# Vector quads ahead of the first strip, and a first GpSimd sum that is added last

## The chip, the cores and the metric

The kernel runs on one core of a Trainium2 chip. The metric is the device time of one launch in microseconds (us), lower is better. The core has a matrix engine (TensorE, PE in the profile), VectorE (DVE), ScalarE (ACT), GpSimd (POOL) and SyncE (SP), which only issues DMAs here. Each engine works through its own instructions in program order and waits on semaphores for the others.

## The reference, cut to what matters

The network is a recommendation tower: 32 embedding tables are read at 512 rows of ids, two interaction layers follow, and then a small dense network. The kernel's time goes into the second interaction layer.

```python
B, F, D = (512, 32, 32)            # rows, fields, embedding size
for W in filters:                  # two layers of 128 maps
    z = jnp.einsum('bhd,bmd->bhmd', x0, prev)     # every field times every map
    z = z.reshape(b, h * m, d)
    cur = jnp.einsum('bpd,pn->bnd', z, W[0])
    cur = jax.nn.relu(cur)
    prev = cur
    outs.append(cur)
result = jnp.sum(jnp.concatenate(outs, axis=1), axis=-1)
h = relu([result, dense_ctx] @ W_top1 + b_top1); h = relu(h @ W_top2 + b_top2); y = h @ W_top3
```

In layer 2 the sum over field h and map m is written as: for each field h, multiply `prev` by that field's filter (128x128), scale the result by x0 of field h, and add over the 32 fields. The matrix engine does the multiplication; the scaling and the adding of 32 products per output is left to the other engines.

## The kernel before, in words

The 512 rows times 32 embedding dimensions are cut into 32 strips of 512 columns (8 tiles of 64 rows, four strips each). Layer 1 of a strip is four matmuls `layer1` (L642) and one `layer1_far` (L646) into the PSUM tile `ps0`. Its result is split into `cur0_hi` (ScalarE, L383) and `cur0_lo` (VectorE, L525), since layer 2 is computed as three matmuls hi*lo, hi*hi and lo*hi (L652 to L654).

Layer 2 of a strip goes by **quads**: one quad is four fields for one block of 128 columns, three matmuls of 512 output columns. A strip has 4 blocks and 8 quads per block. Half of the quads, those of fields 0 to 15, are taken by ScalarE (PSUM tile `act_sums`, 2 banks); the other half by VectorE (`vec_sums`, 4 banks).

- ScalarE scales each of the four 128-column parts of its quad (L409) into `scaled`. GpSimd adds them: eight quads make a **pair** p (two blocks), and `add_pair` runs three adds of 1024 columns (L256), one of 512 (L259) and one of 256 (L264), which leaves two blocks of 128 columns in `part[p % 2]`. Two gathers of embedding rows (L244) stand before each pair on GpSimd's queue. The n-th add of a pair waits until 2n+2 of its quads are scaled.
- VectorE chains its quads (`chain_quads(g)`, L569): a **group** g is two quads, eight operations `cur1 = vec_sums * xs + cur1`. Four groups belong to a pair. The first operation of each block starts from `part` in place of `cur1`, so group 4p waits on GpSimd for the whole sum of pair p (L566).

The order on TensorE is written out by hand. A step `a` (from -1 to 31) has 16 slots, one **unit** each (unit = 16a + slot). In each unit of step 0 and later, TensorE does one quad for VectorE, then one for ScalarE (two in units 3, 7 and 11, where ScalarE's lead grows from 10 to 13 quads), then a piece of layer 1 for strip a+2 in slots 7, 8, 10 and 11 (`TILE_SLOTS`) and 13 (`FAR_SLOT`). In step -1 there are no quads for VectorE: slots 6 to 15 hold ScalarE's quads 0 to 9, slots 11 to 14 the four layer-1 matmuls of strip 1, slot 15 its far one. Quad i of VectorE may be issued when seven of the eight operations on the group of quad i-4 are done (L668, `freed`); ScalarE's quad j when quad j-2 is scaled (L661).

VectorE's step has eight half-slots m (call x = 8a + m): group x first, then `product(a+2, m)` for m = 0, 1, 2 (the products that layer 1 takes), `far_low` at m = 4, `take_cur0` and the sum for layer 1 at m = 6. ScalarE has beside its quads `copy_four` (L418), `far_high` (L426) and `take_cur0` (L383).

Of the kernel before, what the change touches and what calls it, by code (L numbers as in the profile page):

```python
# [35 lines left out]
ALU = mybir.AluOpType  # L36
# [5 lines left out]
MAPS = 128  # L42
# [6 lines left out]
PER_TILE = DIM // DIMS  # L49
# [3 lines left out]
QUAD = 4  # L53
HALF = 8
SLOTS = 16
LEAD = 13
FIRST_LEAD = 10
LEAD_STEP = 4
WARMING = 8
FIRST_TILE_SLOTS = (11, 12, 13, 14)  # L60
FIRST_FAR_SLOT = 15
FIRST_FAR_HIGH_SLOT = 12
# [2 lines left out]
VEC_BANKS = 4  # L65
# [17 lines left out]
def build_cin_tower(nc: bass.Bass, dense_t, ids, bases, table, w_top1, b_top1, w_top2, b_top2, w_top3,  # L83
# [13 lines left out]
    with ExitStack() as ctx:  # L97
# [6 lines left out]
        def sem(name):  # L104
            return ctx.enter_context(nc.semaphore(name))
# [84 lines left out]
        act_scaled = sem("act_scaled")  # L190
        chained = sem("chained")
        part_added = sem("part_added")
        acc0_done = sem("acc0_done")
        acc1_done = sem("acc1_done")
        pooled0_ready = sem("pooled0_ready")
# [15 lines left out]
        def ahead(unit):  # L211

            if unit < 0:
                return max(0, unit + 1 + FIRST_LEAD)
            return min(UNITS, unit + 1 + min(LEAD, FIRST_LEAD + (unit + 1) // LEAD_STEP))

        def place(unit):

# [21 lines left out]
        @block.gpsimd  # L240
        def _(pool):
            def gather(n):
                t, f = n // JOINED, n % JOINED
                nc.gpsimd.indirect_dma_start(  # L244
                    out=emb[:, t, f, :], out_offset=None, in_=table,
                    in_offset=bass.IndirectOffsetOnAxis(ap=ids_sb[:, t, f:f + 1].bitcast(U32), axis=0),
                ).then_inc(gathered[t], DMA)

            def add_pair(p):
                halves = scaled[:, p % 2]  # L250
                total = halves[:, 0]
                for n in range(1, QUAD):
                    pool.wait_ge(act_scaled, HALF * p + 2 * n + 2)
                    if n > 1:
                        pool.wait_ge(part_added, POOL_STEPS * p + n - 1)
                    nc.gpsimd.tensor_tensor(total, total, halves[:, n], ALU.add).then_inc(part_added, 1)  # L256
                four = total.rearrange("p b (h n) -> p b h n", n=MAPS)
                pool.wait_ge(part_added, POOL_STEPS * p + 3)
                nc.gpsimd.tensor_tensor(total[:, :, 0:2 * MAPS], total[:, :, 0:2 * MAPS],  # L259
                                        total[:, :, 2 * MAPS:4 * MAPS], ALU.add).then_inc(part_added, 1)  # L260
                pool.wait_ge(part_added, POOL_STEPS * p + 4)
                if p >= 2:
                    pool.wait_ge(chained, STTS * (p - 2) + 2)
                nc.gpsimd.tensor_tensor(part[:, p % 2], four[:, :, 0], four[:, :, 1],  # L264
                                        ALU.add).then_inc(part_added, 1)

            pool.wait_ge(ids_ready, 1)
            for n in range(EARLY):
                gather(n)
            done, total = EARLY, TILES * JOINED  # L270
            for p in range(PAIRS):
                for n in range(done, min(done + GATHERS, total)):
                    gather(n)
                done += GATHERS
                add_pair(p)
# [219 lines left out]
        def _(dve):  # L495
# [33 lines left out]
            def add(acc, done, a, sums):  # L529
                into = acc[:, a // PER_TILE % 2, :]  # L530
                if a % PER_TILE == 0:
                    nc.vector.tensor_scalar_max(into, sums, 0.0).then_inc(done, 1)
                else:
                    dve.wait_ge(done, a)
                    nc.vector.scalar_tensor_tensor(out=into, in0=sums, scalar=0.0, in1=into, op0=ALU.max,
                                                   op1=ALU.add).then_inc(done, 1)
# [7 lines left out]
            def sum_dims1(t):  # L544
# [2 lines left out]
                                        in_=acc1[:, t % 2].rearrange("p (e n) -> p n e", n=MAPS),  # L547
                                        op=ALU.add, axis=mybir.AxisListType.X).then_inc(pooled1_t_ready, 1)

            def add1(c):  # L550
                dve.wait_ge(chained, 2 * STTS * (c + 1))
                add(acc1, acc1_done, c, cur1[:, c % 2].rearrange("p e n -> p (e n)"))

            def chain_quads(g):

                for i in range(QUAD):
                    for blk in range(2):
                        unit = 2 * g + blk
                        c, e, q = place(unit)
                        p = unit // HALF  # L560
                        if i == 0:
                            dve.wait_ge(vec_sums_ready, unit + 1)
                        first = q == 0 and i == 0
                        nth = 2 * QUAD * g + 2 * i + blk
                        if first and blk == 0:
                            dve.wait_ge(part_added, POOL_STEPS * (p + 1))  # L566
                        if not first:
                            dve.wait_ge(chained, nth - 1)
                        nc.vector.scalar_tensor_tensor(  # L569
                            out=cur1[:, c % 2, e, :],  # L570
                            in0=vec_sums[:, unit % VEC_BANKS, i * MAPS:(i + 1) * MAPS],
                            scalar=factor(c, QUAD * (QUAD + q) + i, e),
                            in1=part[:, p % 2, blk, :] if first else cur1[:, c % 2, e, :],
                            op0=ALU.mult, op1=ALU.add).then_inc(chained, 1)

            def step(a):
                if a >= 0 and a % PER_TILE == 0:
                    dve.wait_ge(xs_ready, XS_PARTS * (a // PER_TILE + 1))
                for m in range(HALF):
                    if a >= 0:  # L580
                        chain_quads(HALF * a + m)
                    if a + 2 < STRIPS:
                        if m < PIECES:
                            product(a + 2, m)
                        if m == 4:
                            far_low(a + 2)
                        if m == 6:
                            take_cur0(a + 2)
                            add(acc0, acc0_done, a + 2, ps0[:])
                    if m == 3 and a >= 1 and (a + 2) % PER_TILE == 0:  # L590
                        sum_dims0((a + 2) // PER_TILE - 1)
                    if m == 5 and a >= 1:
                        add1(a - 1)
                    if m == 7 and a >= 1 and a % PER_TILE == 0:
                        sum_dims1(a // PER_TILE - 1)
# [33 lines left out]
        def _(pe):  # L629
# [34 lines left out]
            def quad_for_vec(i):  # L664
                c, e, q = place(i)
                if i >= VEC_BANKS:
                    g, blk = divmod(i - VEC_BANKS, 2)
                    pe.wait_ge(chained, 2 * QUAD * g + 2 * (QUAD - 1) + blk + 1)  # L668
                quad(vec_sums[:, i % VEC_BANKS, :], c, e, QUAD + q).then_inc(vec_sums_ready, 1)
# [7 lines left out]
            def step(a):  # L677
                turn = turned_in(a)
                for slot in range(SLOTS):
                    unit = SLOTS * a + slot  # L680
                    if unit >= 0:
                        quad_for_vec(unit)
                    for j in range(ahead(unit - 1), ahead(unit)):
                        quad_for_act(j)
                    if a + 2 < STRIPS:
                        if slot == TURN_SLOT and turn is not None:
                            pe.wait_ge(acc0_done, a + 2)
                            turn_x(turn)
                        tile_slots = TILE_SLOTS if a >= 0 else FIRST_TILE_SLOTS
                        if slot in tile_slots:  # L690
                            if slot == tile_slots[0] and turn is not None:
                                pe.wait_ge(x_copied, turn + 2)
                            layer1(a + 2, tile_slots.index(slot))
                        if slot == (FAR_SLOT if a >= 0 else FIRST_FAR_SLOT):
                            layer1_far(a + 2)
                    if a == STRIPS - 1 and slot in (7, 9, 11):
                        m = (slot - 7) // 2
                        if m == 0:
                            pe.wait_ge(top_in, TOP_DMAS * DMA)
                            pe.wait_ge(pooled0_ready, TILES)  # L700
                            pe.wait_ge(acc0_done, STRIPS)
                        if m < ACT_BANKS:
                            pe.wait_ge(act_scaled, UNITS - ACT_BANKS + m + 1)
                        top_early(m)
# [84 lines left out]
```

## Time and profile before

| | us |
|---|---|
| median of 3 runs | 894.68 |
| lowest, highest | 894.07, 896.2 |
| the profiled execution | 894.5 |
| its span in the trace | 892.7 |
| ScalarE scaling (L409), 2048 operations | 585.0 |
| VectorE chaining (L569), 1920 + 128 operations | 523.1 + 41.3 |
| GpSimd adds of 1024 columns (L256), 192 | 461.0 |

The span is the time from the first to the last instruction of one profiled execution; the device time of that execution has 1.8 us around it. A timeline row gives start, duration, engine, line, operation, what it writes and reads, the shapes, how many instructions were merged into the row, and in brackets how long the engine sat idle before it and what ended that. A matmul is issued about 0.23 us after the one before it, while its own duration (0.39 us) reaches until its result has landed, so rows of TensorE overlap.

### The profile page before, as it was taken

The page shows a single profiled execution, that of the slowest core. Times are in us where ns is not written, and L with a number is a line of the kernel's source. Part 1 is how long each engine was busy: PE and PEld are TensorE (multiplying, and loading weights), DVE is VectorE, ACT ScalarE, POOL GpSimd, SP SyncE. Part 2 cuts the span into 40 slices and gives each one's busy share as a digit, 9 for nine tenths or more (in the row PEclk, how much of TensorE's full clock was granted, in tenths as well). Part 3 has the DMA queues.
Part 4 walks back from the last instruction along what each step waited for, and adds up shares of the span by engine and source line. Part 5 has one row for each costly group of instructions (what it writes and reads, how often), then busy time and mean ns, then how long its engine had stood idle before and what let it go on. Part 6 is the DMA issues. An engine that isn't in the chain of part 4 may idle for free.

```text
span 892.7 us, 13315 instructions
## 1 busy us (share of the span) xinstructions
PE 857.3 (96%) x3468; PEld 647.4 (73%) x3468; DVE 750.6 (84%) x2296; ACT 658.2 (74%) x2199; POOL 722.9 (81%) x452
## 2 busy tenths in 40 slices
PE   0699999999999999999999999999999999999998
PEld 0267777777777777777777777777777777777863
DVE  0457899898988999988999999888988989889882
ACT  2188777787877788777877787777787878777832
POOL 6789888988888888888888888888877777777750
PEclk9999999999999999999999999999999999999999
DMA  7660732015330541207330343306320152200000
GB/s 187 150 155 4 156 71 65 10 29 131 72 71 3 117 92 40 53 4 157 71 70 4 70 95 66 71 4 155 72 60 10 24 131 68 69 1 1 1 1 0
DMA packets 41329, 58.32 MB, mean 65 GB/s; under 512 B 22052, under 2 KB 29572, under 8 KB 37157
## 3 DMA queue, kind: packets, MB, share of 16 engines
q1 hardware_dynamic: 36677, 54.88, 26.7%
q0 software_dynamic: 4096, 2.11, 1.8%
q8 instruction: 27, 0.44, 0.2%
q10 hardware_dynamic: 480, 0.49, 0.2%
q14 instruction: 49, 0.40, 0.2%
HBM read 54.29 MB, written 3.15 MB: 64 GB/s over the span
## 4 chain that ended last, share of the span: by engine, by line
PE 94%; POOL 2%; DMA 1%; DVE 1%; ACT 1%; issue 1%; ACTq 0%; SPq 0%
PE vec_sums L652 13%; PE vec_sums L653 13%; PE act_sums L652 13%; PE vec_sums L654 13%; PE act_sums L654 13%; PE act_sums L653 13%; PE ps L642 12%; POOL emb L244 2%; PE ps L646 1%; PE vec_sums L742 1%; DMA x_shift<-x_rows 1%; DVE cur L569 1%; ACT scaled L409 0%; PE ps L635 0%; DMA emb<-table,ids_sb 0%
## 5 line engine op out<-in xcount | busy, mean ns | idle before, releaser
L409 ACT ACTIVATE scaled<-act_sums,xs 128x128 f32<-128x128 f32 x2048 | 585.0, 369 | 170.8 <-PE act_sums L654 170.1
L569 DVE SCALAR_TENSOR_TENSOR cur<-vec_sums,xs,cur 128x128 f32<-128x128 f32 x1920 | 523.1, 342 | 38.5 <-PE vec_sums L654 37.1
L256 POOL TENSOR_TENSOR scaled<-scaled 128x1024 f32<-128x1024 f32 x192 | 461.0, 2401 | 94.6 <-ACT scaled L409 89.4
L652 PE MATMUL vec_sums<-w_lo,cur_hi 128*128 128x512 f32 x512 | 250.7, 490 | 0.4 <-DVE cur L569 0.4
L652 PE MATMUL act_sums<-w_lo,cur_hi 128*128 128x512 f32 x512 | 201.5, 394 | 2.9 <-DVE cur_lo L525 1.5
L653 PE MATMUL vec_sums<-w_hi,cur_hi 128*128 128x512 f32 x512 | 200.3, 391 | 0.0
L654 PE MATMUL vec_sums<-w_hi,cur_lo 128*128 128x512 f32 x512 | 200.1, 391 | 0.0
L654 PE MATMUL act_sums<-w_hi,cur_lo 128*128 128x512 f32 x512 | 199.8, 390 | 0.0
L653 PE MATMUL act_sums<-w_hi,cur_hi 128*128 128x512 f32 x512 | 199.5, 390 | 0.0
L244 POOL DMA_INDIRECT emb<-table,ids_sb x128 | 124.0, 969 | 34.7 <-issue 25.6
L642 PE MATMUL ps<-z,w 128*128 128x512 f32 x256 | 130.4, 592 | 0.9 <-DVE z L512 0.9
L652 PEld LDWEIGHTS vec_sums<-w_lo,cur_hi 128*128 128x128 f32 x512 | 96.3, 188 | 45.7 <-DVE cur L569 16.6
L653 PEld LDWEIGHTS vec_sums<-w_hi,cur_hi 128*128 128x128 f32 x512 | 96.4, 188 | 44.6 <-issue 29.6
L652 PEld LDWEIGHTS act_sums<-w_lo,cur_hi 128*128 128x128 f32 x512 | 96.1, 188 | 27.5 <-ACT scaled L409 4.0
L653 PEld LDWEIGHTS act_sums<-w_hi,cur_hi 128*128 128x128 f32 x512 | 96.1, 188 | 21.4 <-issue 1.0
L654 PEld LDWEIGHTS vec_sums<-w_hi,cur_lo 128*128 128x128 f32 x512 | 96.1, 188 | 21.4
L654 PEld LDWEIGHTS act_sums<-w_hi,cur_lo 128*128 128x128 f32 x512 | 96.1, 188 | 20.0
L259 POOL TENSOR_TENSOR scaled<-scaled 128x512 f32<-128x512 f32 x64 | 90.5, 1414 | 5.0
L512 DVE TENSOR_TENSOR z<-x_shift,ps_four 128x1024 f32<-128x1024 f32 x64 | 77.4, 1209 | 11.8 <-DMA x_shift<-x_rows 7.3
L569 DVE SCALAR_TENSOR_TENSOR cur<-vec_sums,xs,part 128x128 f32<-128x128 f32 x128 | 41.3, 344 | 29.7 <-PE vec_sums L654 29.0
L642 PEld LDWEIGHTS ps<-z,w 128*128 128x128 f32 x256 | 48.2, 189 | 13.5 <-DVE z L512 2.3
L264 POOL TENSOR_TENSOR part<-scaled 128x256 f32<-128x256 f32 x64 | 47.1, 737 | 5.0
(65 smaller groups left out, 310.4 us busy)
## 6 DMA issues: line engine op xcount, KB each, us to landing
x_shift<-x_rows SPq DMA_DIRECT2D x128, 256.0 KB, 4.9
x_four<-x_rows SPq DMA_DIRECT2D x124, 64.0 KB, 2.0
x_shift<-x_rows SPq DMA_DIRECT2D x93, 64.0 KB, 5.2
x_rows<-xt SPq DMA_DIRECT2D x21, 128.0 KB, 2.2
emb<-table,ids_sb POOLq DMA_INDIRECT x128, 2.4
scaled<-w SPq DMA_DIRECT2D x4, 512.0 KB, 6.4
wt<-W_top SPq DMA_DIRECT2D x2, 512.0 KB, 6.2
x_rows<-xt SPq DMA_DIRECT2D x3, 96.0 KB, 2.0
```

Of the source, the lines that this page charges most:

```text
L244: nc.gpsimd.indirect_dma_start(out=emb[:, t, f, :], out_offset=None, in_=table, in_offset=bass.IndirectOffsetOnAxis(ap=ids_sb[:, t, f:f + ...
L256: nc.gpsimd.tensor_tensor(total, total, halves[:, n], ALU.add).then_inc(part_added, 1)
L259: nc.gpsimd.tensor_tensor(total[:, :, 0:2 * MAPS], total[:, :, 0:2 * MAPS], total[:, :, 2 * MAPS:4 * MAPS], ALU.add).then_inc(part_added, 1)
L264: nc.gpsimd.tensor_tensor(part[:, p % 2], four[:, :, 0], four[:, :, 1], ALU.add).then_inc(part_added, 1)
L409: last = nc.scalar.activation(scaled[:, p % 2, q, e % 2, i * MAPS:(i + 1) * MAPS], act_sums[:, j % ACT_BANKS, i * MAPS:(i + 1) * MAPS], AC ...
L512: nc.vector.tensor_tensor(z[:, tiles], x_shift[:, s, tiles], ps_four[:].unsqueeze(1).to_broadcast([P, ST // 2, COLS]), ALU.mult).then_inc( ...
L569: nc.vector.scalar_tensor_tensor(out=cur1[:, c % 2, e, :], in0=vec_sums[:, unit % VEC_BANKS, i * MAPS:(i + 1) * MAPS], scalar=factor(c, QU ...
L642: nc.tensor.matmul(ps0[:], w0[:, t, :], z[:, 1 + t, :], start=(t == 0), stop=False)
L646: nc.tensor.matmul(ps0[:], w0_far[:], far[:], start=False, stop=True).then_inc(l0_done, 1)
L652: nc.tensor.matmul(bank, hi, w1_lo[:, maps], start=True, stop=False)
L653: nc.tensor.matmul(bank, hi, w1_hi[:, maps], start=False, stop=False)
L654: return nc.tensor.matmul(bank, lo, w1_hi[:, maps], start=False, stop=True)
```

## The change

Three things change, in the start of the kernel alone.

The quads for VectorE get a lead of two groups. The four quads of groups 0 and 1 are issued in slots 7 to 10 of step -1, each ahead of ScalarE's quad of that slot; VectorE chains group 0 in half-slot m = 0 of step -1 (ahead of `product(1, 0)`) and group 1 in m = 3. From there on, half-slot x holds group x+2, until x = 12 and x = 20, which hold none (`HOLD_BACK`); from x = 20 on each group is back in its old place.

For pair 0 alone (`LATE_PAIRS = 1`) GpSimd's sum is not the start of VectorE's chain. The chain starts with a plain multiplication (two operations), and `join_late(0)` adds `part` (256 columns) behind group 3. GpSimd's sum of pair 2, which reuses that buffer, waits for this addition.

The wait of group 4p on GpSimd's pair p stays as it was for every p from 1 on. The wait for `xs` moves from the step to the group that needs it.

```diff
--- before.py
+++ after.py
@@ -57,6 +57,10 @@
 FIRST_LEAD = 10
 LEAD_STEP = 4
 WARMING = 8
+FIRST_VEC_SLOTS = (7, 8, 9, 10)
+FIRST_GROUPS = (0, 3)
+HOLD_BACK = (12, 20)
+LATE_PAIRS = 1
 FIRST_TILE_SLOTS = (11, 12, 13, 14)
 FIRST_FAR_SLOT = 15
 FIRST_FAR_HIGH_SLOT = 12
@@ -190,6 +194,7 @@
         act_scaled = sem("act_scaled")
         chained = sem("chained")
         part_added = sem("part_added")
+        joined = sem("joined")
         acc0_done = sem("acc0_done")
         acc1_done = sem("acc1_done")
         pooled0_ready = sem("pooled0_ready")
@@ -213,6 +218,21 @@
             if unit < 0:
                 return max(0, unit + 1 + FIRST_LEAD)
             return min(UNITS, unit + 1 + min(LEAD, FIRST_LEAD + (unit + 1) // LEAD_STEP))
+
+        def groups(x):
+
+
+            if x < 0:
+                return sum(x >= m - HALF for m in FIRST_GROUPS)
+            return x + 1 + len(FIRST_GROUPS) - sum(x >= held for held in HOLD_BACK)
+
+        def quads_for_vec(unit):
+
+            if unit < 0:
+                return sum(unit >= slot - SLOTS for slot in FIRST_VEC_SLOTS)
+            g, blk = divmod(unit, 2)
+            before = groups(g - 1) if g > 0 else len(FIRST_GROUPS)
+            return min(UNITS, 2 * before + (blk + 1) * (groups(g) - before))
 
         def place(unit):
 
@@ -259,7 +279,9 @@
                 nc.gpsimd.tensor_tensor(total[:, :, 0:2 * MAPS], total[:, :, 0:2 * MAPS],
                                         total[:, :, 2 * MAPS:4 * MAPS], ALU.add).then_inc(part_added, 1)
                 pool.wait_ge(part_added, POOL_STEPS * p + 4)
-                if p >= 2:
+                if 2 <= p < 2 + LATE_PAIRS:
+                    pool.wait_ge(joined, p - 1)
+                elif p >= 2:
                     pool.wait_ge(chained, STTS * (p - 2) + 2)
                 nc.gpsimd.tensor_tensor(part[:, p % 2], four[:, :, 0], four[:, :, 1],
                                         ALU.add).then_inc(part_added, 1)
@@ -547,8 +569,17 @@
                                         in_=acc1[:, t % 2].rearrange("p (e n) -> p n e", n=MAPS),
                                         op=ALU.add, axis=mybir.AxisListType.X).then_inc(pooled1_t_ready, 1)
 
+            def join_late(p):
+                c, e = p // 2, 2 * (p % 2)
+                dve.wait_ge(part_added, POOL_STEPS * (p + 1))
+                dve.wait_ge(chained, STTS * (p + 1))
+                total = cur1[:, c % 2, e:e + 2, :]
+                nc.vector.tensor_tensor(total, total, part[:, p % 2], ALU.add).then_inc(joined, 1)
+
             def add1(c):
                 dve.wait_ge(chained, 2 * STTS * (c + 1))
+                if 2 * c < LATE_PAIRS:
+                    dve.wait_ge(joined, min(LATE_PAIRS, 2 * c + 2))
                 add(acc1, acc1_done, c, cur1[:, c % 2].rearrange("p e n -> p (e n)"))
 
             def chain_quads(g):
@@ -562,10 +593,15 @@
                             dve.wait_ge(vec_sums_ready, unit + 1)
                         first = q == 0 and i == 0
                         nth = 2 * QUAD * g + 2 * i + blk
-                        if first and blk == 0:
+                        if first and blk == 0 and p >= LATE_PAIRS:
                             dve.wait_ge(part_added, POOL_STEPS * (p + 1))
                         if not first:
                             dve.wait_ge(chained, nth - 1)
+                        if first and p < LATE_PAIRS:
+                            nc.vector.tensor_scalar_mul(
+                                cur1[:, c % 2, e, :], vec_sums[:, unit % VEC_BANKS, i * MAPS:(i + 1) * MAPS],
+                                factor(c, QUAD * (QUAD + q) + i, e)).then_inc(chained, 1)
+                            continue
                         nc.vector.scalar_tensor_tensor(
                             out=cur1[:, c % 2, e, :],
                             in0=vec_sums[:, unit % VEC_BANKS, i * MAPS:(i + 1) * MAPS],
@@ -574,11 +610,14 @@
                             op0=ALU.mult, op1=ALU.add).then_inc(chained, 1)
 
             def step(a):
-                if a >= 0 and a % PER_TILE == 0:
-                    dve.wait_ge(xs_ready, XS_PARTS * (a // PER_TILE + 1))
                 for m in range(HALF):
-                    if a >= 0:
-                        chain_quads(HALF * a + m)
+                    x = HALF * a + m
+                    for g in range(groups(x - 1), min(groups(x), UNITS // 2)):
+                        if g % (HALF * PER_TILE) == 0:
+                            dve.wait_ge(xs_ready, XS_PARTS * (g // (HALF * PER_TILE) + 1))
+                        chain_quads(g)
+                        if g % QUAD == QUAD - 1 and g // QUAD < LATE_PAIRS:
+                            join_late(g // QUAD)
                     if a + 2 < STRIPS:
                         if m < PIECES:
                             product(a + 2, m)
@@ -678,8 +717,8 @@
                 turn = turned_in(a)
                 for slot in range(SLOTS):
                     unit = SLOTS * a + slot
-                    if unit >= 0:
-                        quad_for_vec(unit)
+                    for i in range(quads_for_vec(unit - 1), quads_for_vec(unit)):
+                        quad_for_vec(i)
                     for j in range(ahead(unit - 1), ahead(unit)):
                         quad_for_act(j)
                     if a + 2 < STRIPS:
```

## Rows read from the trace of the kernel before

**Rows 1.** Page, busy time, share of the span and instructions of each engine.
```profile
PE 857.3 (96%) x3468; PEld 647.4 (73%) x3468; DVE 750.6 (84%) x2296; ACT 658.2 (74%) x2199; POOL 722.9 (81%) x452
```

**Rows 2.** Page, the chain that ended last, shares by engine.
```profile
PE 94%; POOL 2%; DMA 1%; DVE 1%; ACT 1%; issue 1%; ACTq 0%; SPq 0%
```

**Rows 3.** Windows: stretch, length, busy time (count) by engine, clock, DMA share, GB/s.
```profile
44.30:57.50 13.20, 11.77 (x40) 7.14 (x41) 4.67 (x5) 11.34 (x40) 10.04 (x7) 1.00 0.98 219
57.50:85.50 28.00, 28.00 (x115) 21.20 (x114) 21.62 (x64) 23.26 (x80) 25.86 (x18) 1.00 0.12 26
```

**Rows 4.** Timeline of TensorE, step -1 to unit 0.
```profile
44.87 0.39 PE L654 MATMUL act_sums<-w_hi,cur_lo 128*128 128x512 f32 x1
...
45.56 0.39 PE L654 MATMUL act_sums<-w_hi,cur_lo 128*128 128x512 f32 x1
46.49 0.50 PE L652 MATMUL act_sums<-w_lo,cur_hi 128*128 128x512 f32 x1 [0.54 <-ACT scaled L409]
...
49.24 0.40 PE L654 MATMUL act_sums<-w_hi,cur_lo 128*128 128x512 f32 x1
50.23 0.50 PE L652 MATMUL act_sums<-w_lo,cur_hi 128*128 128x512 f32 x1 [0.59 <-ACT scaled L409]
...
51.03 1.02 PE L642 MATMUL ps<-z,w 128*128 128x512 f32 x2
...
57.48 0.40 PE L652 MATMUL vec_sums<-w_lo,cur_hi 128*128 128x512 f32 x1
```

**Rows 5.** Timeline of ScalarE, step -1.
```profile
45.29 3.34 ACT L409 ACTIVATE scaled<-act_sums,xs 128x128 f32<-128x128 f32 x12 [1.84 <-PE act_sums L654]
48.50 0.61 ACT L418 COPY ps_four<-x_four 128x512 f32<-128x512 f32 x1
...
53.80 0.62 ACT L426 CAST far<-z 96x512 fp32r<-96x512 f32 x1
54.34 1.14 ACT L409 ACTIVATE scaled<-act_sums,xs 128x128 f32<-128x128 f32 x4
```

**Rows 6.** Timeline of GpSimd, pairs 0 and 1.
```profile
55.56 2.38 POOL L256 TENSOR_TENSOR scaled<-scaled 128x1024 f32<-128x1024 f32 x1 [0.41 <-ACT scaled L409]
...
60.28 0.96 POOL L244 DMA_INDIRECT emb<-table,ids_sb  x1
...
62.51 7.51 POOL L256 TENSOR_TENSOR scaled<-scaled 128x1024 f32<-128x1024 f32 x3
...
71.46 0.74 POOL L264 TENSOR_TENSOR part<-scaled 128x256 f32<-128x256 f32 x1
```

**Rows 7.** Timeline of VectorE, steps -1 and 0.
```profile
54.45 1.25 DVE L519 SCALAR_TENSOR_TENSOR far<-z,far 32x512 fp32r<-32x512 f32 x1 [2.30 <-ACT far L426]
59.12 0.69 DVE L525 SCALAR_TENSOR_TENSOR cur_lo<-ps,cur_hi 128x512 fp32r<-128x512 f32 x1 [3.42 <-ACT cur_hi L383]
...
66.18 2.15 DVE L569 SCALAR_TENSOR_TENSOR cur<-vec_sums,xs,cur 128x128 f32<-128x128 f32 x8
68.25 1.20 DVE L512 TENSOR_TENSOR z<-x_shift,ps_four 128x1024 f32<-128x1024 f32 x1
...
72.30 0.35 DVE L569 SCALAR_TENSOR_TENSOR cur<-vec_sums,xs,part 128x128 f32<-128x128 f32 x1 [0.77 <-POOL part L264]
```

**Rows 8.** Timeline of TensorE around unit 8 of step 0.
```profile
70.11 1.02 PE L642 MATMUL ps<-z,w 128*128 128x512 f32 x2
70.57 0.80 PE L652 MATMUL vec_sums<-w_lo,cur_hi 128*128 128x512 f32 x1
71.20 0.40 PE L653 MATMUL vec_sums<-w_hi,cur_hi 128*128 128x512 f32 x1
...
85.53 0.39 PE L652 MATMUL vec_sums<-w_lo,cur_hi 128*128 128x512 f32 x1
```

**Rows 9.** Line L718 in 28 to 33, then 33.5 to 38 us: ns min/median/max.
```profile
L718 PE MATMUL vec_sums<-w,ident x5: 1051/1057/1190, 28.7 to 32.2; 128*128 128x512 f32 x5
...
L718 PE MATMUL vec_sums<-w,ident x11: 592/592/627, 33.1 to 37.4; 128*128 128x512 f32 x11
```

## The prediction

> **What bounds the kernel now.** I read the page's busy times first. TensorE is busy for 96% of the span, VectorE for 84%, GpSimd for 81% [rows 1]. The chain that ended last runs through TensorE for 94% of its length [rows 2]. So only two things can change the time: how many matmuls there are (the change leaves that alone), and for how long TensorE has none that it may issue. The windows say where that is. From 57.5 us on TensorE is busy through whole stretches, while in step -1, from 44.3 to 57.5, it is busy for 11.8 of 13.2 us [rows 3]. The timeline of TensorE shows the holes there: a quad's next matmul is issued 0.23 us after the last one, but from 45.56 to 46.49 and from 49.24 to 50.23 it waits for ScalarE to free one of its two banks [rows 4]. There are four such holes (before ScalarE's quads 2, 3, 4 and 5); less the 0.23 they come to 0.70 + 0.24 + 0.36 + 0.76 = 2.06 us. From 51.03 on, where layer 1 of strip 1 comes between the quads, there are none until 57.48.
>
> ScalarE is the reason: it needs 1.07 us for a quad (twelve operations from 45.29, the next thing starts at 48.50, and 3.21/3 = 1.07), and `copy_four` and `far_high` take 0.5 to 0.6 us more [rows 5], where TensorE needs 3 x 0.23 = 0.69.
>
> GpSimd is the second view that matters. Pair 0 ends at 60.1, and pair 1 runs without a hole from its gathers at 60.28 to 71.46 + 0.74 = 72.20 [rows 6]. It is at its own limit: 12 us a pair. VectorE waited for it once, before group 4, and only 0.77 us, until 72.30 [rows 7].
>
> **Part 1: the four quads in step -1.** They fill the holes. They are 4 x 0.69 = 2.76 us of TensorE's work. I carry the queue through with the durations above (ScalarE starts 0.03 us after the last matmul of a quad has landed, 44.87 + 0.39 = 45.26 against 45.29 [rows 4, 5]). ScalarE's quad 1 is issued at 45.79 and not at 45.09, so its scaling starts at 46.68, and from there ScalarE goes on without a gap: quad 2 scaled at 49.20, `copy_four(1)` to 49.74, quad 3 at 50.79, 4 at 51.97, 5 at 53.04, `copy_four(2)` to 53.58, quad 6 at 54.63, `far_high(1)` to 55.18, quad 7 at 56.24 (54.34 + 1.14 = 55.48 before [rows 5]). TensorE: quad 0 at 44.32, then V0, 1, V1, 2, V2, 3, V3, 4 without a hole to 50.63; quad 5 waits for quad 3 and ends at 51.64; then four times layer 1 (0.87 us each: in the like place of step 0, 0.46 until the next matmul's issue and 0.40 more behind it, 70.11 to 70.57 and 71.20 - 70.57 - 0.23 [rows 8]) and a quad, and the far one at 57.88. Step 0 starts at 58.11 in place of 57.48. That is 0.63 later with 4 quads = 2.73 us (at 0.683) of later work done: a **gain of 2.1 us**. It can't be over 2.5, the holes and what restarting after them costs.
>
> VectorE gets 16 chain operations in step -1, 2.07 us a group (68.25 - 66.18 [rows 7]). Group 0 ends at 49.3 and `product(1, 0)` waits for `copy_four(1)` until 49.83 anyway. Group 1 ends at 54.85, before the input of `far_low(1)` at 55.18. Both are hidden: VectorE's idle time before 54.45 and 59.12 is 2.3 and 3.4 us [rows 7].
>
> **Part 2: the late addition.** It takes the wait for pair 0 off group 0; without it the four quads would be stuck until 60.9. Two multiplications stand in for two fused operations; one lies between 0.35 (128 columns) and 1.20 us (1024 columns [rows 7]), and I take 0.35, its own size. `join_late(0)`, 256 columns, has the same bounds up to 1.25 (`far_low`, both inputs in SBUF as here); I take 0.5. It stands at x = 1, where VectorE is about to wait over 5 us (next part), so neither reaches the end; without that cover each would cost its own length at most. GpSimd's new wait in pair 2 is for an addition that is done near 67, some 20 us ahead.
>
> **Part 3: the lead meets GpSimd.** Group 4 moves from x = 4 to x = 2, and its wait on pair 1 moves with it. Pair 0 on GpSimd depends on quad 7, scaled 0.76 later than before, so pair 1 ends at 72.20 + 0.76 = 72.96. Nothing in the change makes it earlier. VectorE in its turn: `cur0_lo` at 59.80, group 2 at 61.0, `product(2, 0)`, group 3 at 64.2, the join, `product(2, 1)` to 67.6. Then it stands at group 4 until 73.06. Before, it was served at 72.30 with 0.77 us of waiting, since it came two groups later. Queued behind that wait are `product(2, 2)` and every later group.
>
> TensorE comes to unit 8 at 70.57 + 0.41 + 0.63 = 71.61 (the layer-1 matmul issued at 70.11 ends 0.41 behind the quad's first issue [rows 8]). There it now wants quad 12, whose bank is free when seven of group 4's eight operations are done: 73.06 + 6 x 0.26 + 0.35 = 74.97, with the semaphore 75.05. So **TensorE stalls 3.4 us, 3.5 with the restart** (0.79 for a quad after a wait). In the kernel before this same bank was wanted only four units later.
>
> The stall holds back ScalarE's quads 20 to 23 too, which stand behind it on TensorE. Quad 23 is issued at 81.70 and scaled at 83.72; GpSimd's third add of pair 2 starts at 83.80, takes 2.38, and the two small adds end 2.18 behind it (72.20 - 62.51 - 7.51 [rows 6]): pair 2 at 88.36, VectorE's group 8 (x = 6, earlier by two as well) from 88.46, bank free for quad 20 at 90.46. TensorE is there (unit 16) at 89.63: **0.8, with restart 0.9**. VectorE then has `cur0_lo` and a sum (1.2 us) ahead of group 9, and quad 22 waits too: **0.4, with restart 0.5**. Pair 3 ends at 101.2; its group 12 frees quad 28's bank at 103.2, and since x = 12 holds no group, quad 28 comes in unit 26, near 105.5: no wait. From there the lead is given back, and the units without a quad (24, 25, 40, 41) have layer 1 in slot 8; ScalarE's quads stay 1.4 us or more apart, above its 1.07. I price them at nothing.
>
> **Sum.** -2.1 + 3.5 + 0.9 + 0.5 = +2.8 us. The profiled execution took 894.5, so 897.3; the median was 894.68, 0.2 above, so **897.5 us**. What this measurement can tell from no change is 0.3%, 2.7 us, so the forecast sits just over that bound: 892.0 to 897.4 counts as the same.
>
> **The clock, a rival.** The first five of the warming matmuls (L718), after TensorE had idled, took 1.06 us each, the other eleven 0.59 [rows 9]: the first five ran at the lower of its two levels (1.2 GHz), the others at the upper (2.4). In the interior of the trace no idle time is over 1.5 us, and the granted clock is 1.00 in both stretches [rows 3]. A stall of 3.4 us is longer than any of those. If the clock fell there as it stood at the start, the work behind it would cost 5 x (1.06 - 0.59) = 2.3 us more: 899.8. The Trainium skill, "TensorE: Matmul & The Clock Gate", section "Why this matters for your kernels", advises against idle gaps between bursts of matmuls because the clock can drop back to half; by that rule this change could lose more than the wait itself. No interior row here is long enough to test it.
>
> **Rivals.**
> - *All three stalls*, as summed: 897.5, between 896.5 and 898.8 by the small terms. Chance 0.50.
> - *Only the first stall.* VectorE and GpSimd make up what they lost before units 16 and 18: +1.4, 896.1. For it: those two terms are below 1 us. Against it: both follow from quad 12's time by fixed steps. Chance 0.22.
> - *The clock falls in the stall*: 899.8. Chance 0.14.
> - *More lateness than summed*, where VectorE's backlog (5.5 us at 16% of spare time) also delays layer 1's products or a later bank: +1 to +2, about 899. Against it: `product(2, 2)` is done at 76.3, ahead of the layer-1 matmul at 80. Chance 0.08.
> - *The other side: the holes are filled and the wait is paid by VectorE alone.* VectorE has spare time, so a late group 4 need not hold TensorE. The place is quad 12's bank; it decides if pair 1 is ready 3.4 us before 72.96, that is before 69.6. Then -2.1: 892.6, at best 892.2. Against it: pair 1 has no hole to lose [rows 6], of which its five adds alone are 9.6 us. Chance 0.04; 0.02 more for anything better.
>
> The range reaches from the lower edge of the second case to the clock's: **895.0 to 899.9**. Slower by over 0.3%: about half of the first case and a bit more, all of the clock and lateness, 0.53; same 0.45; faster 0.02.
>
> **What would show it.** In the changed trace: the first quad for VectorE near 45.1; ScalarE without holes from 46.7; step 0 starting near 58.1; VectorE idle 5 to 6 us before group 4, released by GpSimd at 73; TensorE idle 3.4 us in front of unit 8 (near 71.6) and under 1 us near 90 and 93; the clock's level behind it in the length of the matmuls. If VectorE is served earlier than 70, or TensorE passes unit 8 without a wait, the forecast is wrong.

## The result: 0.36% slower, and the profile after

The changed kernel takes 898.4 us (median of 8 runs, 896.78 to 899.09) against 895.2 us for the kernel before (8 runs, 893.87 to 896.2). The ratio is 1.0036, 95% interval 1.0026 to 1.0045: 3.2 us slower, with 897.5 forecast. The profiled execution took 899.09, with a span of 897.3.

TensorE's waits, longest in total first (who waited for whom: us in total, times, longest), of the changed kernel:

```profile
PE act_sums L674 <- DMA emb<-table,ids_sb: 25.0, 1, 25.0
PE vec_sums L691 <- DVE cur L605: 4.3, 4, 3.1
PE vec_sums L757 <- DMA x_rows<-xt: 1.8, 1, 1.8
PE act_sums L691 <- DVE cur_lo L547: 1.5, 1, 1.5
```

Of the kernel before, the rows for the same two causes:

```profile
PE act_sums L652 <- ACT scaled L409: 1.3, 3, 0.6
PE vec_sums L652 <- DVE cur L569: 0.4, 1, 0.4
```

The waits for ScalarE's `scaled` are gone. The waits for a VectorE chain have grown from 0.4 to 4.3 us, and one of them is 3.1 us long. In this execution step -1 begins at 43.40 us, in the one before at 44.32, so places are compared by their distance from there. TensorE's timeline (as in [rows 4, 8]), first the stretch before step 0, then the stall in front of unit 8:

```profile
43.40 0.47 PE L691 MATMUL act_sums<-w_lo,cur_hi 128*128 128x512 f32 x1 [1.50 <-DVE cur_lo L547]
...
44.17 0.40 PE L691 MATMUL vec_sums<-w_lo,cur_hi 128*128 128x512 f32 x1
...
49.40 0.39 PE L693 MATMUL act_sums<-w_hi,cur_lo 128*128 128x512 f32 x1
49.85 0.50 PE L691 MATMUL act_sums<-w_lo,cur_hi 128*128 128x512 f32 x1
...
57.12 0.39 PE L691 MATMUL vec_sums<-w_lo,cur_hi 128*128 128x512 f32 x1
...
69.69 1.02 PE L681 MATMUL ps<-z,w 128*128 128x512 f32 x2
73.84 0.79 PE L691 MATMUL vec_sums<-w_lo,cur_hi 128*128 128x512 f32 x1 [3.12 <-DVE cur L605]
74.43 0.63 PE L692 MATMUL vec_sums<-w_hi,cur_hi 128*128 128x512 f32 x1
...
79.55 0.63 PE L691 MATMUL act_sums<-w_lo,cur_hi 128*128 128x512 f32 x1
79.98 0.44 PE L692 MATMUL act_sums<-w_hi,cur_hi 128*128 128x512 f32 x1
80.25 0.39 PE L693 MATMUL act_sums<-w_hi,cur_lo 128*128 128x512 f32 x1
...
92.15 0.50 PE L691 MATMUL vec_sums<-w_lo,cur_hi 128*128 128x512 f32 x1 [0.60 <-DVE cur L605]
...
95.42 0.50 PE L691 MATMUL vec_sums<-w_lo,cur_hi 128*128 128x512 f32 x1 [0.25 <-DVE cur L605]
```

The reader is to see three things. The holes of step -1 are filled: one of 0.22 us is left (49.40 to 49.85). The next row that matters is the stall, from 69.69 + 0.87 = 70.56 (0.87 us is what a layer-1 matmul takes, as in the prediction) to 73.84, **3.28 us**, with two small ones at 92 and 95. And behind the stall a matmul takes 0.63 us in place of 0.39, until about 79.9. By distance the signs came where they were forecast: VectorE's first quad 0.77 us behind the first matmul (0.8 forecast), step 0 at 13.72 (13.79), the stall at 27.16 (27.29). The windows say why the matmuls take longer behind the stall (stretch, length, busy time and count by engine, TensorE's granted clock, DMA share, GB/s):

```profile
58.10:71.60 13.50, 12.62 (x53) 9.32 (x51) 9.11 (x21) 12.15 (x43) 12.50 (x9) 1.00 0.19 36
71.60:75.00 3.40, 1.16 (x3) 0.97 (x4) 3.12 (x9) 0.11 (x1) 2.93 (x4) 0.74 0.07 9
75.00:80.00 5.00, 5.00 (x12) 3.20 (x11) 2.71 (x11) 1.14 (x4) 1.55 (x1) 0.50 0.00 0
80.00:90.00 10.00, 10.00 (x41) 7.55 (x40) 4.63 (x16) 7.47 (x26) 7.09 (x4) 1.00 0.00 1
```

From 75 to 80 us TensorE is busy all the time, at half its clock: 1.2 GHz. Together with the stretch before it that makes 6.8 us at the lower level (2 x 0.26 x 3.40 + 5.0). VectorE and GpSimd show where the wait comes from (as in [rows 6, 7]):

```profile
65.41 1.96 DVE L577 TENSOR_TENSOR cur<-cur,part 128x256 f32<-128x256 f32 x1
67.29 0.67 DVE L530 TENSOR_TENSOR z<-x_shift,ps_four 96x512 f32<-96x512 f32 x1
71.88 0.61 DVE L605 SCALAR_TENSOR_TENSOR cur<-vec_sums,xs,part 128x128 f32<-128x128 f32 x2 [3.92 <-POOL part L286]
...
90.19 0.61 DVE L605 SCALAR_TENSOR_TENSOR cur<-vec_sums,xs,part 128x128 f32<-128x128 f32 x2 [4.69 <-POOL part L286]
```

```profile
62.13 7.50 POOL L276 TENSOR_TENSOR scaled<-scaled 128x1024 f32<-128x1024 f32 x3
...
71.06 0.72 POOL L286 TENSOR_TENSOR part<-scaled 128x256 f32<-128x256 f32 x1
```

VectorE waited for GpSimd's `part` once before, 0.77 us [rows 7]. Now it waits 3.9 and 4.7 us for it, and TensorE waits behind VectorE. For pair 2 GpSimd itself stood waiting for ScalarE's quads, which stand behind the stall on TensorE:

```profile
81.90 2.77 POOL L276 TENSOR_TENSOR scaled<-scaled 128x1024 f32<-128x1024 f32 x1 [5.36 <-ACT scaled L431]
```

### The profile page after: what moved, and what is told of

Same layout as the page of the kernel before. It is cut to its first block, busy times and chain, and to the rows that moved or that the text cites. A ratio compares the mean times of both kernels' runs of the same rounds, so it can differ in the third digit from the quotient of the medians.

```text
span 897.3 us, 13318 instructions
## 1 busy us (share of the span) xinstructions
PE 860.2 (96%) x3468; PEld 649.7 (72%) x3468; DVE 752.8 (84%) x2297; ACT 656.8 (73%) x2199; POOL 722.9 (81%) x452
## 4 chain that ended last, share of the span: by engine, by line
PE 91%; POOL 4%; DVE 2%; DMA 1%; ACT 1%; issue 1%; ACTq 0%; SPq 0%; POOLq 0%; DVEq 0%
PE vec_sums L691 13%; PE vec_sums L692 13%; PE vec_sums L693 13%; PE act_sums L693 12%; PE act_sums L691 12%; PE act_sums L692 12%; PE ps L681 12%; POOL emb L264 2%; POOL scaled L276 1%; DVE cur L605 1%; PE ps L685 1%; PE vec_sums L781 1%; DMA x_shift<-x_rows 1%; ACT scaled L431 1%; POOL scaled L279 0%
```

## The experiments

In each the edit is to the changed kernel unless said otherwise. Ratios are to the kernel before, of runs on the same chip. The trace gives each run's mean granted clock over the span, and it matters here. A run at 1.000 shows TensorE at its upper level throughout, except for the slow start of the warming matmuls [rows 9]: that one is not in this mean, which is 1.000 for the profile of the kernel before too. The two profiles at 0.998 that are shown below spent 3.4 us at the lower level (2 x (0.37 x 3.6 + 0.12 x 3.0) in one, 2 x (0.20 x 4.0 + 0.18 x 5.0) in the other). Of the kernel before 24 of 31 runs in the first group of experiments were at 1.000, with a median of 894.24, and seven were at 0.998, between 895.5 and 896.26.

**Two late additions.**

```diff
-LATE_PAIRS = 1
+LATE_PAIRS = 2
```

> The changed kernel with LATE_PAIRS = 2: GpSimd's sum of pair 1 is added behind the chain too, so group 4 no longer waits for it; the lead is the same. Theory (the lost time is the wait of group 4 on pair 1, passed on through quad 12's bank, and the lower clock that follows it): the stall of 3.3 us and the slow clock go. Pair 2 is then what group 8 waits for at x = 6: pair 2 ends near 85.3 at GpSimd's own pace, bank free 2.1 later at 87.4, TensorE there at 86.2: 1.3 us with the restart, and 0.5 at quad 22. Sum -2.2 + 1.8 = -0.4 against the kernel before: ratio 0.999 to 1.000, clock 1.000. Rival A (the addition itself, 1.96 us on VectorE, is what costs): one more addition, so slower than the changed kernel, ratio 1.0036 or above. Rival B (moving quads into step -1 costs, whatever the wait): ratio near 1.003.

Measured: 895.21 us, ratio 1.0001 (0.9992 to 1.001); the medians alone would give 1.0010, as six of the eleven runs, and only a quarter of the kernel before's, are at the lower clock. Its five runs at a clock of 1.000 have a median of 893.86, 0.4 us below 894.24, which is the sum to the tenth. One more addition made the kernel faster, so rivals A and B fall. The first stall is gone and the second is TensorE's longest from step 0 on; this is TensorE's timeline:

```profile
87.40 0.50 PE L691 MATMUL vec_sums<-w_lo,cur_hi 128*128 128x512 f32 x1 [1.07 <-DVE cur L605]
...
90.67 0.50 PE L691 MATMUL vec_sums<-w_lo,cur_hi 128*128 128x512 f32 x1 [0.23 <-DVE cur L605]
```

That the clock would be 1.000 was wrong for six of eleven runs. In the profiled one it is not at these stalls that the clock is down but at the end of the kernel (windows, TensorE alone):

```profile
870.00:876.00 6.00, 5.64 (x27) 1.00 0.00 0
876.00:880.00 4.00, 2.90 (x9) 0.80 0.00 0
880.00:885.00 5.00, 5.00 (x11) 0.82 0.00 0
885.00:894.00 9.00, 7.03 (x17) 1.00 0.00 0
```

The last layers leave TensorE short waits there. That is the one place where a profile of a kernel without the stall showed a low clock; in the runs of the kernel before at 0.998 the place itself was not seen. Why the clock was down in six of eleven runs here, against seven of 31 of the kernel before, is not shown.

**Three late additions.**

```diff
-LATE_PAIRS = 1
+LATE_PAIRS = 3
```

> The changed kernel with LATE_PAIRS = 3. Theory: no wait on GpSimd reaches TensorE. Pair 3 ends near 97.4, group 12 frees quad 28's bank at 99.5, and TensorE is at unit 26 at 100.5. Only the gain of step -1 is left: -2.2 us against the kernel before, ratio 0.9975, clock 1.000. Rival A (the additions cost 2 us each on VectorE and it comes late with them): ratio 1.005 or above. Rival C (a gain in step -1 that is hidden elsewhere, say behind GpSimd later): ratio 1.000.

Measured: 892.46 us, ratio 0.9979 (0.9971 to 0.9988). Nine of twelve runs are at 1.000, with a median of 892.24: 2.0 us below 894.24. This is the gain of step -1 alone, and it is all there: rival C falls, and so does rival A. In the windows (columns as above, all engines) TensorE is busy throughout, across the places of all three stalls:

```profile
57.00:70.00 13.00, 13.00 (x57) 10.31 (x56) 10.34 (x26) 11.25 (x40) 12.09 (x8) 1.00 0.31 67
70.00:84.00 14.00, 14.00 (x55) 10.09 (x55) 12.20 (x38) 10.61 (x38) 13.02 (x9) 1.00 0.01 3
84.00:98.00 14.00, 14.00 (x65) 11.44 (x63) 11.99 (x34) 12.00 (x42) 12.87 (x10) 1.00 0.19 39
```

It beats both kernels: 1.9 us faster than the one before by the ratio (0.0021 x 894), and 5 to 6 us faster than the changed one (0.0057 x 894 = 5.1 by the ratios, 898.4 - 892.46 = 5.9 by the medians).

**The late addition alone.**

```diff
-FIRST_VEC_SLOTS = (7, 8, 9, 10)
-FIRST_GROUPS = (0, 3)
-HOLD_BACK = (12, 20)
+FIRST_VEC_SLOTS = ()
+FIRST_GROUPS = ()
+HOLD_BACK = ()
```

> The late addition alone: LATE_PAIRS = 1 with no quads in step -1 and no lead. Theory: group 0 did not wait for pair 0 before, and the addition stands where VectorE has slack (the bank of group 4 is wanted at unit 12, 5 us later), so ratio 1.000, TensorE's waits as before. Rival A (the 1.96 us addition costs): +2 us, ratio 1.002.

Measured: 894.6 us, ratio 1.0005 (0.9996 to 1.0014); the eight runs at 1.000 have a median of 894.44, 0.2 above 894.24. The addition costs nothing that can be told from no change. It took 0.82 us in this kernel, so this run does not price one of 1.96; late3, which has three of them, up to 1.98 us, and its full gain, does. TensorE's three waits on ScalarE, 1.3 us, are in its trace as before.

**The stall filled.** Three matmuls (`FILLERS = 3`) whose result is overwritten run where TensorE would idle.

```diff
                     for i in range(quads_for_vec(unit - 1), quads_for_vec(unit)):
+                        if i == 12:
+                            pe.wait_ge(act_scaled, 19)
+                            for n in range(FILLERS):
+                                nc.tensor.matmul(act_sums[:, 0, :], ident[:], w0[:].rearrange("p t n -> p (t n)"),
+                                                 start=True, stop=True)
                         quad_for_vec(i)
```

> The changed kernel with three additional matmuls (fp32, 512 columns, 0.87 us each) in front of quad 12, where TensorE waits; their result is overwritten. They fill 2.6 us of the 3.3 us stall and add no other work. Theory (the clock falls because TensorE idles there, and costs 1.7 to 3 us in the runs in which it falls): clock 1.000 in every run, quad 12 issued at the same distance from step 0 as before, and 1.7 us or more less than the changed kernel: ratio to the kernel before about 1.001 to 1.003. Rival (the clock's fall costs nothing, since GpSimd and VectorE bound this stretch anyway): the same ratio as the changed kernel, 1.0036.

Measured: 897.08 us, ratio 1.0032 (1.0021 to 1.0043), clock 1.000 in four of seven runs, where all were expected. That interval holds both theories, so it was run again beside the changed kernel:

> The kernel with three filling matmuls in the stall once more, beside the changed kernel on the same chip. Theory: the share of runs with a lowered clock is that of the kernel before (about a quarter, from the end of the kernel), not that of the changed one; runs at 1.000 take what the changed kernel's runs at 1.000 take. Rival (filling does nothing): the same share and the same median as the changed kernel.

> The changed kernel once more, for the clock run by run. Theory (the lower clock comes with the 3.3 us stall in most executions and costs about 1.7 us a time, on top of +2.6 for the waits): ratio 1.003 to 1.005, most runs with a mean clock of 0.998 or 0.996, and the few at 1.000 near 896.8. Rival (the clock is as in the kernel before, down in a quarter of the runs at its end): a quarter of the runs.

Measured: the changed kernel 898.52, ratio 1.0051 (1.0038 to 1.0064), five of five runs at 0.998 or 0.996; with the filling 896.88, ratio 1.0036 (1.0023 to 1.0049), four of five at 1.000. Over both groups 4 of 12 runs of the filled kernel had the clock down, and 12 of 13 of the changed kernel; of the kernel before it was 7 of 31 and 1 of 11. The filled kernel's timeline has TensorE idle for only 0.54 us in front of quad 12, at full clock, and quad 12 stands 16.72 us behind the start of step 0 (57.62 to 74.34), as in the changed kernel (57.12 to 73.84):

```profile
71.06 2.74 PE L725 MATMUL act_sums<-w,ident 128*128 128x512 f32 x6
74.34 0.50 PE L692 MATMUL vec_sums<-w_lo,cur_hi 128*128 128x512 f32 x1 [0.54 <-DVE cur L606]
74.68 0.40 PE L693 MATMUL vec_sums<-w_hi,cur_hi 128*128 128x512 f32 x1
```

The eight filled runs at 1.000 have a median of 896.88, the one run of the changed kernel at 1.000 took 896.78, its twelve other runs 897.8 to 898.7 at 0.998 (ten) and 899.1 and 899.8 at 0.996. So the change without the clock comes to +2.6 us (896.88 - 894.24), and the lower clock comes on top in nearly every run, at about 1.6 us (898.5 - 896.9). The rival, that the slow clock is hidden behind GpSimd, falls by these groups of runs; the two intervals of the ratio alone, 1.0023 to 1.0049 and 1.0038 to 1.0064, overlap and would not have told it. In the second profile of the changed kernel the fall is 3.4 us long (windows, TensorE alone):

```profile
70.00:73.40 3.40, 1.01 (x3) 1.00 0.00 0
73.40:77.00 3.60, 2.89 (x7) 0.63 0.05 9
77.00:80.00 3.00, 3.00 (x11) 0.88 0.00 0
80.00:84.00 4.00, 4.00 (x17) 1.00 0.00 0
```

**Without the gathers ahead of pair 1.** They are made up behind the others.

```diff
             for p in range(PAIRS):
-                for n in range(done, min(done + GATHERS, total)):
-                    gather(n)
-                done += GATHERS
+                if p != 1:
+                    for n in range(done, min(done + GATHERS, total)):
+                        gather(n)
+                    done += GATHERS
```

> The changed kernel, but GpSimd skips its two gathers ahead of pair 1 and makes them up at the end of the gathers, so pair 1's sum comes 2.4 us earlier. Theory (the stall at quad 12 is set by the end of pair 1 on GpSimd): first stall 0.9 in place of 3.3 us, no lowered clock there, the two later stalls (0.8 and 0.4), which follow from ScalarE's quad 23, stay: -2.2 + 1.0 + 0.9 + 0.5 = +0.2, ratio 1.000, at most a quarter of the runs with a lowered clock. Rival (the stall comes from VectorE's own backlog or the 2 us addition): unchanged, 1.0036.

Measured: 896.66 us, ratio 1.0032 (1.002 to 1.0045). The forecast of 1.000 is missed. GpSimd's timeline says why:

```profile
59.89 0.74 POOL L286 TENSOR_TENSOR part<-scaled 128x256 f32<-128x256 f32 x1
62.12 2.41 POOL L276 TENSOR_TENSOR scaled<-scaled 128x1024 f32<-128x1024 f32 x1 [1.49 <-ACT scaled L432]
64.84 4.95 POOL L276 TENSOR_TENSOR scaled<-scaled 128x1024 f32<-128x1024 f32 x2 [0.31 <-ACT scaled L432]
...
71.23 0.72 POOL L286 TENSOR_TENSOR part<-scaled 128x256 f32<-128x256 f32 x1
```

With 2.4 us of work taken away GpSimd stood waiting for ScalarE's quads 1.49 and 0.31 us. ScalarE's quads were the next limit, right behind GpSimd's own; and ScalarE in its turn waited 0.2 us for TensorE ahead of nearly every one of them, so it is TensorE's order that sets when they come. The stall shrank from 3.28 to 2.55 us only (70.59 + 0.87 to 74.01 in this kernel), and the clock fell in fewer runs: three of five stayed at 1.000, with a median of 896.37. The ratio's interval holds the rival's 1.0036 too, so the time alone decides nothing; the trace does. Counted from the first matmul of step -1 (44.25 here, 43.40 in the changed kernel) pair 1 ended 0.68 us earlier and the stall was 0.73 shorter. VectorE stood idle for 3.92 us ahead of the sum in both kernels, so neither its backlog nor the addition set the time. So the stall does follow pair 1, but pair 1 can't be had much earlier from GpSimd's side.

**The lead kept to the end.**

```diff
-HOLD_BACK = (12, 20)
-LATE_PAIRS = 1
+HOLD_BACK = ()
+LATE_PAIRS = 3
 ...
+                        if first and blk == 0 and p % 2 == 0 and c >= 2:
+                            dve.wait_ge(acc1_done, c - 1)
                         if first and blk == 0 and p >= LATE_PAIRS:
```

> LATE_PAIRS = 3 as in late3, and HOLD_BACK = (): the lead of two groups is kept to the end (group 8c also waits for the sum that reads its buffer). It tests the step priced at nothing, the giving back of the lead. Theory (with a lead of two, each pair's sum is late for the bank that hangs on it): the last of a pair's quads for ScalarE is issued 6 units ahead of the quad that needs the bank, and from its issue to the free bank are 8.8 us; in the odd pairs 6 units are 8.4 us to there. So 0.4 to 0.5 us a strip, 8 to 20 us in all, ratio 1.01 to 1.02. Rival (giving back the lead is neutral, it could be kept): 0.998 as late3.

Measured: 922.0 us, ratio 1.0332 (1.0298 to 1.0366). The added wait keeps a buffer from being written before VectorE's own earlier sum has read it. The direction is as expected, the size beyond it: 28 us more than before, not 8 to 20. Its waits (PEld is TensorE's loading of weights):

```profile
DVE cur L607 <- POOL part L286: 93.2, 54, 3.3
PEld vec_sums L693 <- DVE cur L607: 69.8, 155, 2.5
PE vec_sums L693 <- DVE cur L607: 12.7, 35, 1.7
```

What late3 gets rid of is here in most of the 64 pairs: 54 waits for GpSimd, and TensorE behind them waits for VectorE's banks. Its matmuls show 12.7 us of that; how the rest of the 28 us adds up was not worked out. The steps at x = 12 and x = 20 that hold no group are what limits the loss to the start.

## Why the prediction was right, point by point

- **The gain of step -1.** Forecast 2.1 us, measured 2.0 (late3, runs at full clock), or in the trace 57.12 - 43.40 = 13.72 us from quad 0 to step 0 against 13.16 before [rows 4], with 2.73 us more done: 2.2. One reading was off by little: ScalarE still has a gap of 0.22 us ahead of quad 2 (before 47.10), where none was forecast.
- **The first stall.** Forecast 3.4 us, measured 3.28. late2 takes away the wait on pair 1 and adds work to VectorE, and the stall goes.
- **The two stalls that follow.** Forecast 0.8 and 0.4; measured from the issues, 92.15 - 91.39 = 0.76 and 95.42 - 95.01 = 0.41. The path is the forecast one, by way of ScalarE's late quads (GpSimd's 5.36 us of waiting before 81.90), though the lower clock lengthened that wait too.
- **The sum without the clock.** Forecast +2.8, measured +2.6 on the filled kernel. late2, with the second and third stall alone, was forecast at -0.4 and measured at -0.4.
- **The clock: the step that missed.** The prediction held it for a rival with a chance of 0.14, at 2.3 us. It happened in 12 of 13 runs, and a time of its own in the sum was what was missing: +1.6. The price was too high because five warming matmuls at the lower clock stood for it. So the median came out 3.2 to 4.4 us above the kernel before (the two groups of runs) and not 2.8. That the first of these is so close to 2.8 is in part luck: four of the eight runs of the kernel before took 895.7 to 896.2, as its runs at 0.998 did in the experiments, and raised its median to 895.2. By the Trainium skill ("TensorE: Matmul & The Clock Gate", section "Why this matters for your kernels") a gap between bursts can drop the clock; the windows of the changed kernel agree with it, 0.50 behind a wait of 3.1 us, and the rival should have had the larger chance.
- **"GpSimd is at its own limit" in pair 1.** True of the trace, but read as if it were alone: the quads that ScalarE hands over were only 0.7 us behind it, as nogather showed. It changed nothing in the sum, since the change takes no work from GpSimd.
- **The late addition.** Forecast 0.5 us, measured 1.96, which is above the bound of 1.25 that the prediction gave it. It was hidden, as forecast, behind the wait that followed; that wait was 3.92 us for it (before 71.88) and not 5 to 6.
- **Giving back the lead at no price.** Right for the two held half-slots: from 98 us until the last layers late3 shows one wait of TensorE, 0.4 us, which the kernel before has too, and it has the full gain.

## What to carry to other kernels

Filling a hole ahead of the steady state means that everything behind it arrives earlier, so the next consumer of a slower producer comes earlier too: look for the producer's finish time, not only for the hole. Where an order is fixed by hand, moving a wait two steps forward and deferring only its first instance leaves the second instance in the way; deferring as many as the lead has to cross (three here) turned 3 us of loss into 2 us of gain. And a stall of the matrix engine near 3 us is to be priced with its clock (1.6 us here), not only with its length.

## What the runs showed of the hardware

- **A wait of 3.1 us was enough to lower TensorE's clock** in nearly every run, for 3.4 to 6.8 us. The place was seen in two profiles; for the other runs there is the mean clock. With the wait cut to 0.5 us by filling, the share of runs with a fall was a third, and with 2.4 us two of five; the kernel before, without such a wait, had 8 of 42. Where in those runs it fell was not seen.
- **The same kernel has runs with and without a fall.** The kernel before varied between 893.8 and 894.7 at a mean clock of 1.000, and between 895.5 and 896.3 at 0.998, so its spread is two clusters and not noise around one value. Comparing runs of the same mean clock told differences of 0.4 us.
- **VectorE's addition of two SBUF operands ended just behind GpSimd's operation.** 256 columns took from 0.42 to 1.98 us. VectorE's three such additions in the kernel with three late pairs:

```profile
66.21 1.98 DVE L577 TENSOR_TENSOR cur<-cur,part 128x256 f32<-128x256 f32 x1
80.24 0.42 DVE L577 TENSOR_TENSOR cur<-cur,part 128x256 f32<-128x256 f32 x1
93.52 1.75 DVE L577 TENSOR_TENSOR cur<-cur,part 128x256 f32<-128x256 f32 x1
```

  and GpSimd's adds around them:

```profile
62.95 7.50 POOL L276 TENSOR_TENSOR scaled<-scaled 128x1024 f32<-128x1024 f32 x3
...
77.53 5.40 POOL L276 TENSOR_TENSOR scaled<-scaled 128x1024 f32<-128x1024 f32 x2
...
87.49 7.50 POOL L276 TENSOR_TENSOR scaled<-scaled 128x1024 f32<-128x1024 f32 x3
```

  Taken one by one, the second of GpSimd's first three adds ends at 65.52 + 2.39 = 67.91 and VectorE's at 68.19; the third of the last three ends at 92.59 + 2.40 = 94.99 and VectorE's at 95.27. In the changed kernel it is 64.69 + 2.40 = 67.09 and 67.37. Each time VectorE ends 0.28 us behind GpSimd. The addition that took 0.42 us began at 80.24, between two of GpSimd's adds: one had ended at 80.20, the next began at 80.34. So the addition seems to be held until GpSimd's operation under way is over. The Trainium skill ("VectorE: DVE Perf Modes", section "Two Vector instructions with no wait between them") names a second SBUF read interface that VectorE shares with GpSimd; these rows agree with it, but no run here took GpSimd's work away, so the cause is argued and not shown.
